# Flamingo block in one launch: the quantised rows of the feed-forward stage are transposed by DMA instead of on TensorE

### What is the reference?

```python
def act_quant(x):
    scale = 127.0 / jnp.clip(jnp.max(jnp.abs(x), axis=-1, keepdims=True), EPS)
    return jnp.clip(jnp.round(x * scale), -128.0, 127.0) / scale
def weight_quant(w):
    scale = 1.0 / jnp.clip(jnp.mean(jnp.abs(w)), EPS)
    return jnp.clip(jnp.round(w * scale), -1.0, 1.0) / scale
def bitlinear(x, w):
    return jnp.einsum('bsd,hd->bsh', act_quant(x), weight_quant(w))
def _L0_ffn_ref(x, w1, w2, w3):                      # w1, w3: [1408, 512]; w2: [512, 1408]
    h = jax.nn.silu(bitlinear(x, w1)) * bitlinear(x, w3)
    return bitlinear(h, w2)
x = x + jnp.tanh(g_xattn[0]) * _L0_xattn_ref(_layernorm(x), ...)   # attention over x and the context
x = x + jnp.tanh(g_ffn[0]) * _L0_ffn_ref(_layernorm(x), ...)
```

### What was edited?

`xq` and `hq` are transposed by DMA transfers from SBUF to SBUF that SyncE issues: one transfer for the input rows of a tile and two for its hidden rows (768 and 640 columns). The transposes on TensorE and their copies out of PSUM are left out, except for the hidden rows of the very last tile. The banks that held transposed rows become a third pair for the up-projection and a second bank for the down-projection. TensorE's order becomes the up-projection of one tile, then the down-projection of the tile before; the special order of the first and the last pair is dropped. SyncE issues the transfers and the stores of the output in one fixed order. Two semaphores, `pool_go` and `dve_go`, become one, `go`.

```diff
@@ -172,10 +173,11 @@
         PT_BANK, AV_BANK = banks[6], banks[7]
 
 
-        SPARE = banks[5], banks[6]
-        XQ_PS = banks[4][:, 0:2 * P].bitcast(bf16).rearrange("p (c t) -> p c t", c=DC)
-        H_PS = [banks[5][:, 0:4 * P].bitcast(bf16).rearrange("p (c t) -> p c t", c=8),
-                banks[6][:, 0:3 * P // 2].bitcast(bf16).rearrange("p (c t) -> p c t", c=3)]
+        UP = [(banks[4], banks[5]), (banks[0], banks[1]), (banks[2], banks[3])]
+        Y_BANK = banks[6:8]
+        HC = (range(0, 6), range(6, FC))
+        END_PS = [banks[4][:, 0:3 * P].bitcast(bf16).rearrange("p (c t) -> p c t", c=6),
+                  banks[5][:, 0:5 * P // 2].bitcast(bf16).rearrange("p (c t) -> p c t", c=5)]
 
         def k_new(bank):
             return bank[:, 0:4 * TQ].rearrange("p (e u t) -> p u e t", e=2, u=2)
...
-            with eng.Fori(0, PAIRS) as i:
-                for u in range(2):
-                    eng.wait_ge(y_ok[u], i + 1)
-                    eng.dma_start(y_t[bass.ds(2 * i + u, 1), :, :].rearrange("a p d -> (a p) d"), yb[:, u, :]).then_inc(y_out[u], 16)
+
+            def turn_x(i, u, first=False):
+                eng.wait_ge(xq_ok[u], i + 1)
+                if not first:
+                    eng.wait_ge(ab_mm[2], 2 * i + u - 1)
+                eng.sem_inc(go, 1)
+                eng.dma_start_transpose(xqT[:, u, :, :], xq[:, u, :]).then_inc(xqT_in[u], 16)
+
+            def turn_h(i, u, first=False):
+                if not first:
+                    eng.wait_ge(w2_mm[u], i)
+                for n, a in enumerate(HALVES):
+                    eng.wait_ge(hq_ok[u], 2 * i + n + 1)
+                    eng.sem_inc(go, 1)
+                    eng.dma_start_transpose(hqT[:, u, HC[n].start:HC[n].stop, :], hq[:, u, a]).then_inc(hT_in[n][u], 16)
+
+            def store_y(i, u):
+                eng.wait_ge(y_ok[u], i + 1)
+                eng.dma_start(y_t[bass.ds(2 * i + u, 1), :, :].rearrange("a p d -> (a p) d"), yb[:, u, :]).then_inc(y_out[u], 16)
+
+            for u in range(2):
+                turn_x(0, u, first=True)
+            turn_h(0, 0, first=True)
+            turn_x(1, 0)
+            store_y(0, 0)
+            turn_h(0, 1, first=True)
+            turn_x(1, 1)
+            with eng.Fori(1, PAIRS - 1) as i:
+                store_y(i - 1, 1)
+                turn_h(i, 0)
+                turn_x(i + 1, 0)
+                store_y(i, 0)
+                turn_h(i, 1)
+                turn_x(i + 1, 1)
+            store_y(PAIRS - 2, 1)
+            turn_h(PAIRS - 1, 0)
+            store_y(PAIRS - 1, 0)
+            store_y(PAIRS - 1, 1)
...
-                eng.wait_ge(xq_mm[u], i)
-                eng.sem_inc(pool_go, 1)
+                eng.wait_ge(xqT_in[u], 16 * i)
+                eng.sem_inc(go, 1)
                 eng.tensor_scalar(xq[:, u, :], xc[:, u, :], -MAGIC, 1.0, ALU.add, ALU.mult).then_inc(xq_ok[u], 1)
 
             def quant_h(i, u, halves=HALVES):
                 for n, a in enumerate(halves):
                     eng.wait_ge(hr_ok[u], 2 * i + n + 1)
-                    eng.wait_ge(h_mm[u], i)
-                    eng.sem_inc(pool_go, 1)
+                    eng.wait_ge(hT_in[n][u], 16 * i)
+                    eng.sem_inc(go, 1)
                     eng.tensor_scalar(hq[:, u, a], hid[:, u, a], -MAGIC, 1.0, ALU.add, ALU.mult).then_inc(hq_ok[u], 1)
...
@@ -521,25 +554,19 @@
                 nc.scalar.activation(xc[:, u, :], x1[:, bass.ds(2 * i + u, 1), :].rearrange("p a d -> p (a d)"),
                                      ACT.Identity, bias=nmean2[:, bass.ds(2 * i + u, 1)]).then_inc(xc_ok[u], 1)
 
-            def silu(i, u, j, first=False):
+            def silu(i, u, j):
                 c, n = HCH[j]
-                k, turn = bank_turn(u, j)
-                a = SPARE[0] if first and j == 2 else banks[k]
-                act.wait_ge(ab_mm[k], 3 * i + turn + 1)
+                act.wait_ge(ab_mm[j], 2 * i + u + 1)
                 if j == 0:
                     act.wait_ge(xdq_ok[u], i + 1)
                     act.wait_ge(hq_ok[u], 2 * i)
-                nc.scalar.activation(hid[:, u, c:c + n], a[:, 0:n], ACT.Silu,
+                nc.scalar.activation(hid[:, u, c:c + n], UP[j][0][:, 0:n], ACT.Silu,
                                      scale=xdq[:, u, 0:1]).then_inc(silu_ok[u], 1)
 
-            def xqT_copy(i, u):
-                act.wait_ge(xq_mm[u], i + 1)
-                nc.scalar.copy(xqT[:, u, :, :], XQ_PS).then_inc(xqT_ok[u], 1)
-
-            def hT_copy(i, u, n=8):
-                act.wait_ge(h_mm[u], i + 1)
-                act.wait_ge(w2_mm[u], i)
-                nc.scalar.copy(hqT[:, u, 0:n, :], H_PS[0][:, 0:n, :]).then_inc(hT_a[u], 1)
+            def end_copy():
+                act.wait_ge(end_mm[0], 1)
+                act.wait_ge(w2_mm[1], PAIRS - 1)
+                nc.scalar.copy(hqT[:, 1, 0:6, :], END_PS[0]).then_inc(end_a, 1)
 
             def round_h(i, u, halves=HALVES):
                 act.wait_ge(hmul_ok[u], i + 1)
...
+            def tile(i, u, last=False):
+                for j in range(3):
+                    silu(i, u, j)
                 if not last:
-                    center(i + 1, 0)
-                silu(i, 1, 0)
-                round_h(i, 0)
-                silu(i, 1, 1)
-                silu(i, 1, 2)
-                hT_copy(i, 0)
-                if not last:
-                    xqT_copy(i + 1, 0)
-                    center(i + 1, 1)
-                round_h(i, 1, HALVES[0:1] if last else HALVES)
+                    center(i + 1, u)
+                round_h(i, u, HALVES[0:1] if last and u else HALVES)
...
+            def tile(i, u, first=False, last=False):
+                hidden(i, u, 0)
+                hidden(i, u, 1)
                 h_max(i, u, 0)
-                hidden(i, u, (2,))
+                hidden(i, u, 2)
                 h_max(i, u, 1)
-                h_scale(i, u)
-                x_scale(i + 1, u)
-                result(i + u - 1, 1 - u)
...
                 if not first:
+                    result(i + u - 1, 1 - u)
...
@@ -1040,101 +1011,60 @@
+
+            def up(i, u, first=False):
+                pe.wait_ge(xqT_in[u], 16 * i + 16)
+                for j, (a, n) in enumerate(HCH):
+                    if first and j == 2:
+                        for s in x1_ok:
+                            pe.wait_ge(s, PAIRS)
+                    if not first:
+                        pe.wait_ge(h_ok[j], 2 * i + u)
+                    products(UP[j][0][:, 0:n], [(xqT[:, u, c, :], WQ[:, c, a:a + n]) for c in range(DC)])
+                    products(UP[j][1][:, 0:n], [(xqT[:, u, c, :], WQ[:, 4 + c, a:a + n])
+                                                for c in range(DC)]).then_inc(ab_mm[j], 1)
+
+            def down_part(u, chunks):
+                for c in chunks:
+                    ins = nc.tensor.matmul(Y_BANK[u][:, :], hqT[:, u, c, :], w2q[:, c, :], start=(c == 0), stop=(c == FC - 1))
+                return ins
+
+            def down(i, u, first=False):
+                pe.wait_ge(hT_in[0][u], 16 * i + 16)
+                if not first:
                     pe.wait_ge(y_ok[u], i)
+                down_part(u, HC[0])
+                pe.wait_ge(hT_in[1][u], 16 * i + 16)
+                down_part(u, HC[1]).then_inc(w2_mm[u], 1)
+
+            def transpose_end(n):
+                u = 1
+                pe.wait_ge(h_ok[0], NT)
+                pe.wait_ge(last_q if n else hq_ok[u], 1 if n else 2 * PAIRS - 1)
+                for c in HC[n]:
+                    ins = nc.tensor.transpose(END_PS[n][:, c - HC[n].start, :], hq[:, u, c * P:(c + 1) * P], identb[:, :])
+                ins.then_inc(end_mm[n], 1)
+
+            up(0, 0, first=True)
+            up(0, 1)
+            down(0, 0, first=True)
+            up(1, 0)
+            down(0, 1, first=True)
+            up(1, 1)
+            down(1, 0)
+            with pe.Fori(2, PAIRS) as i:
+                up(i, 0)
+                down(i - 1, 1)
+                up(i, 1)
+                down(i, 0)
+            transpose_end(0)
+            transpose_end(1)
+            pe.wait_ge(y_ok[1], PAIRS - 1)
+            pe.wait_ge(end_a, 1)
+            down_part(1, HC[0])
+            pe.wait_ge(end_b, 1)
+            down_part(1, HC[1]).then_inc(w2_mm[1], 1)
...
```

More of the change, by code:

```diff
@@ L114, in flamingo_kernel @@
         oT = [sb(f"oT_{s}", [P, 2, DC, P], f32r, half2) for s in ("hi", "lo")]
+        hqT = sb("hqT", [P, 2, FC, P], bf16, half2)
+        xqT = sb("xqT", [P, 2, DC, P], bf16, half2)
         bn2 = sb("bn2", [P, NT * 6], fp32, half2)
@@ L122, in flamingo_kernel @@
         xq = sb("xq", [P, 2, D], bf16, half2)
-        xqT = sb("xqT", [P, 2, DC, P], bf16, half2)
         hid = sb("hid", [P, 2, F], fp32, half2)
         hq = sb("hq", [P, 2, F], bf16, half2)
-        hqT = sb("hqT", [P, 2, FC, P], bf16, half2)
         yb = sb("yb", [P, 2, D], fp32, half2)
@@ L150, in flamingo_kernel @@
```

(183 more changed lines are left out.)

### What did one profiled run look like?

One profiled execution on the slowest core, in us unless ns is written; L12 is line 12 of the kernel. 1 busy time (PEld: TensorE's weight loads), 2 busy tenths in 40 slices (PEclk: granted clock), 3 DMA queues, 4 the chain that ended last, 5 costly groups with the idle time before them and its releaser, 6 DMA issues.

```text
span 455.6 us, 7203 instructions
## 1 busy us (share of the span) xinstructions
PE 407.4 (89%) x2386; PEld 309.0 (68%) x2400; DVE 238.1 (52%) x494; ACT 216.1 (47%) x313; POOL 194.9 (43%) x134
## 2 busy tenths in 40 slices
PE   2997775889999979987987998999998999999995
PEld 2976674768897867876875896888853555555542
DVE  5565054427634223322322424377768787888874
ACT  4442122214324446737737724232246777777761
POOL 1685376265558744545545543001104324243330
PEclk9999979979999997998998999999999999999999
DMA  7765955947542773582682363455200101001001
GB/s 277 249 202 160 250 181 194 242 152 259 167 160 89 215 250 121 195 266 101 230 267 99 131 193 106 147 171 166 106 1 11 38 23 46 23 23 46 23 23 69
DMA packets 19381, 64.65 MB, mean 142 GB/s; under 512 B 1876, under 2 KB 2900, under 8 KB 18980
## 3 DMA queue, kind: packets, MB, share of 16 engines
q1 hardware_dynamic: 19364, 64.43, 43.9%
HBM read 57.08 MB, written 7.34 MB: 141 GB/s over the span
## 4 chain that ended last, share of the span: by engine, by line
PE 64%; DMA 17%; issue 6%; POOL 5%; DVE 3%; ACT 3%; SPq 1%; DVEq 0%; POOLq 0%; ACTq 0%
PE bank L915 58%; DMA vraw<-ctx 11%; POOL v_lo L339 3%; DMA ffn_raw<-wffn 3%; DMA ffn_raw<-woT 3%; PE bank L1069 1%; PE bank L972 1%; POOL v_hi L337 1%; PE bank L955 1%; DVE hid L789 1%; ACT hid L547 1%; PE bank L922 1%; DVE hamax L798 1%; PE bank L1080 1%; PE bank L1028 1%
## 5 line engine op out<-in xcount | busy, mean ns | idle before, releaser
L915 PE MATMUL bank<-ffn_ternary,xqT 128*128 128x512 bf16 (+1 forms) x334 | 70.5, 361 | 1.1 <-DVE hid L789 1.0
L337 POOL TENSOR_SCALAR v_hi<-vraw 125x1536 fp32r<-125x1536 f32 x16 | 23.8, 1485 | 87.6 <-DMA vraw<-ctx 67.7
L362 POOL TENSOR_SCALAR hq<-hid 128x768 bf16<-128x768 f32 (+1 forms) x27 | 20.8, 781 | 85.7 <-ACT hid L547 85.7
L339 POOL TENSOR_TENSOR v_lo<-vraw,v_hi 125x1536 fp32r<-125x1536 f32 x16 | 55.7, 3480 | 1.3
L915 PEld LDWEIGHTS bank<-ffn_ternary,xqT 128*128 128x128 bf16 x336 | 32.2, 98 | 33.8 <-issue 2.4
L332 POOL TENSOR_TENSOR kT_lo<-kraw,kT_hi 128x1500 fp32r<-128x1500 f32 x16 | 50.1, 3134 | 1.3
L915 PE MATMUL bank<-xT_hi,wk_hi 128*128 128x224 f32 x128 | 36.4, 285 | 5.3 <-DVE qT_lo L634 5.3
L915 PE MATMUL bank<-kT_hi,qT_hi 128*112 128x488 f32 x64 | 28.1, 440 | 12.9 <-issue 12.0
L330 POOL TENSOR_SCALAR kT_hi<-kraw 128x1500 fp32r<-128x1500 f32 x16 | 25.2, 1577 | 29.9 <-PE bank L915 18.8
L789 DVE SCALAR_TENSOR_TENSOR hid<-bank,xdq,hid 128x512 f32<-128x512 f32 (+1 forms) x42 | 29.4, 703 | 16.4 <-ACT hid L532 15.7
L915 PE MATMUL bank<-xT_hi,wq_hi 128*128 128x224 f32 x128 | 36.5, 285 | 1.5 <-DVE xT_lo L628 1.5
(11 more groups left out here) (131 smaller groups left out, 1029.4 us busy)
## 6 DMA issues: line engine op xcount, KB each, us to landing
ffn_raw<-wffn SPq DMA_DIRECT2D x24, 704.0 KB, 10.5
kraw<-ctxT SPq DMA_DIRECT2D x16, 750.0 KB, 8.1
vraw<-ctx SPq DMA_DIRECT2D x16, 750.0 KB
xb<-x SPq DMA_DIRECT2D x16, 224.0 KB, 6.1
o_dram<-ob SPq DMA_DIRECT2D x16, 224.0 KB, 9.7
ot<-o_dram SPq DMA_DIRECT2D x14, 256.0 KB, 2.7
x<-x SPq DMA_DIRECT2D x7, 512.0 KB, 3.9
out<-yb SPq DMA_DIRECT2D x14, 256.0 KB, 2.0
```

Source lines behind the costliest of these rows:

```text
L337: eng.tensor_scalar(vv[HI][0:CK, u, 0:3, :], vraw[:, :, :], 1.0, 0.0, ALU.mult, ALU.add).then_inc(vc_hi[u], 1)
L339: eng.tensor_tensor(vv[LO][0:CK, u, 0:3, :], vraw[:, :, :], fr(vv[HI][0:CK, u, 0:3, :]), ALU.subtract).then_inc(v_split[u], 1)
L362: eng.tensor_scalar(hq[:, u, a], hid[:, u, a], -MAGIC, 1.0, ALU.add, ALU.mult).then_inc(hq_ok[u], 1)
L915: ins = nc.tensor.matmul(dst, a, b, start=(n == 0), stop=(n == len(pairs) - 1))
```

### How long did it take before?

| | |
|---|---|
| median of 3 runs | 459.56 us (458.58 to 463.59) |
| span of the profiled execution | 455.6 us |
| TensorE matmuls busy | 407.4 us (89%) |
| VectorE busy | 238.1 us (52%) |
| ScalarE busy | 216.1 us (47%) |
| GpSimd busy | 194.9 us (43%) |
| share of TensorE in the chain that ended last | 64% |

### Faster or slower?

Run time went up by 2.6%.

The kernel became slower: 474.06 us (471.4 to 475.11) against 461.57 us for the kernel before (the three runs stated above and one more, 458.58 to 463.59). The ratio is 1.026, with a 95% interval of 1.020 to 1.032.

The account below looks back on a forecast made before the run. TensorE was taken to bound the loop; a tile falls from 7.97 to 7.49 us, 0.48 us less, some 6 us over 13 tiles, with nothing counted for start or tail, giving 454.0 us, between 446 and 473.

Parts of the forecast that it names:

- TensorE bounded the loop before: Steady feed-forward loop: a tile of 128 rows takes 7.97 us, TensorE running from one group straight into the next.
- only a part of what a long way costs is paid: Steady loop: half the way's excess over 6.92 us is paid; (8.06 + 6.92) / 2 = 7.49 us per tile.
- A misread row: TensorE's trace before: input rows' transposes hold it 0.44 us; without these and the hidden rows' 0.61 us, a tile needs 6.92 us.
- 447 us: Kernel's end if the transposing transfers land like the plain 256 KB store, which takes 2.0 us.
- the way from the end of the up-projection to the transposed rows: Each tile in the loop: 8.06 us with the transfer, where 6.92 us may pass before TensorE waits.
- Transfer: SyncE's DMA queue: 3.2 us taken for the first of three transposing transfers queued per tile; no row showed one.
- The prediction's break-even: Transposing transfer time in the loop at which the change neither gains nor loses: 4.2 us.
- Work up to the first quantised half: From the up-projection's end (364.33) to the first of two quantisations (369.19): 4.86 us, read from the kernel before.
- the strongest way to be slower: Three transposing transfers take turns, the effective one 6 us: way 10.9 us, tile 8.9 us, kernel near 472 us.

### Why was the prediction wrong?

The prediction was 454.0 us, faster; the kernel takes 474.06 us and is 2.6% slower.

**The main cause.** The transposed hidden rows come back to TensorE too late: it waits about 2.55 us in each pair of tiles, and a pair takes 17.92 us where it took 15.93 us. There are two reasons, and neither is the transfer itself. In SyncE's fixed order the transposing transfers stand behind the store of the tile before; with both transfers put ahead of the store, and nothing else changed, the kernel took 464.31 us, 9.8 us less. And ScalarE's loop now starts at the first pair of tiles, with a table load in each of its six passes; with the first pair moved ahead of the loop, and nothing else changed, it took 465.81 us, 8.3 us less. With both it took 461.13 us, 12.9 us less and the same as the kernel before (ratio 1.000, 0.997 to 1.003).

The two effects overlap by some 5 us in these times (9.8 + 8.3 - 12.9). In pairs at full clock they don't: such a pair takes 17.3 us in the changed kernel, 16.4 us with only the transfers put ahead of the store, 16.8 us with only the table load out of the loop and 15.9 us with both, and 0.9 + 0.5 = 1.4. Six pairs make 8.4 of the 12.9 us. The rest goes with TensorE's clock as far as the traces show it. Only with both causes in place did TensorE wait about 2.55 us in every pair, and in two of four pairs there its granted clock fell to 0.90 and 0.92 on average, which made these pairs 1.1 to 1.4 us longer; with the table load gone and the order kept, the wait was 2.1 us and one such fall was left in the loop, and with only the order changed the wait was 1.65 us and none was left. That either edit by itself takes away most of this loss would explain the overlap; the two traced falls are only some 2.5 us of it, and the rest was not traced.

**What was right.** TensorE bounded the loop before, and only a part of what a long way costs is paid. The way is the time from the end of a tile's up-projection to its transposed hidden rows. The prediction held that, as up- and down-projections alternate, a tile takes half of the sum of the way and of TensorE's own work on a tile. With the measured way of 9.9 us in the tile that waits, that gives (9.9 + 7.1) / 2 = 8.5 us; 8.65 us was measured at full clock and 8.96 us as the mean of four pairs. That TensorE's clock would fall in the waits had no term.

**A misread row.** Without its transposes a tile needs 7.14 us of TensorE, where the prediction had 6.92 us. It took the four transposes of the input rows for 0.44 us, from their start to the first record of the down-projection. But that row of the trace before counts 10 of the down-projection's 11 matmuls, and the eleven transposes of the hidden rows take 0.61 us, so four are worth about 0.22 us. A missing first record of 0.22 us would explain both, and 7.97 - 0.61 - 0.22 is the 7.14 us that the changed kernel shows. So the most that the change could give was 0.83 us for a tile and not 1.05 us. (Two of the prediction's totals are also a little loose: 13 tiles at 0.48 us less than 459.56 us make 453.3 us and not 454.0 us, and at 1.05 us less 445.9 us and not 447 us.)

**The step that failed: the way from the end of the up-projection to the transposed rows.** The prediction had 8.06 us: 4.86 us up to the first quantised half and 3.2 us for the transfer. In the tile of a pair in which TensorE waits it was 9.9 us (379.14 to 389.01). In the next tile of that pair, at the lower clock, it was 10.9 us (386.28, which is 381.52 plus the 4.76 us of an up-projection, to 397.13), but there the rows arrived before TensorE was free.

- Transfer: 2.7 us from issue to landing against 3.2 us. The prediction's break-even hung on this term, and it was on the safe side.
- Waiting behind the store: 1.1 us in the tile that waits and 2.4 us in the next, a term that the sum didn't have. The store waits for the result rows, which VectorE computes only after the scales of the current tile, so in SyncE's program a late, unimportant store blocked an urgent transfer. The order was to be read in the diff.
- Work up to the first quantised half: 6.0 us and 5.7 us against 4.86 us, which was taken from the kernel before as if the change left it alone. The table load is one part. In the kernel with both causes undone it is still 5.5 us (401.15, which is 396.39 plus 4.76 us, to 406.65). TensorE's transposes used to stand between the second and the third chunk of the up-projection (0.61 us) and gave VectorE time for its maximum over the first two. Now the third chunk follows at once, and more of that maximum lies in the way: before it ended 1.0 us after the up-projection (at 365.32, after 364.33), in the kernel with both causes undone 1.7 us after it (at 402.85, after 401.15). The 0.7 us between them are about the difference of 5.5 and 4.86 us. VectorE's rows of the two kernels:

```profile
364.11 1.21 DVE L798 TENSOR_REDUCE hamax<-hid 128x1 f32<-128x1024 f32 x1
```

```profile
401.63 1.22 DVE L799 TENSOR_REDUCE hamax<-hid 128x1 f32<-128x1024 f32 x1
```

The prediction named a way of 10.9 us, a tile of 8.9 us and 472 us as the strongest way to be slower. The tile and the time came out near these, but that was luck: its reason, three transfers that take turns, didn't hold. With all of them kept and issued in time the loss was gone, and the measured mean of 8.96 us has pairs at a lower clock in it.

**The table load.** In the trace it takes 1.28 us and stands ahead of the first function of every pair. The Trainium skill says in "ScalarE activation tables: per-element evaluation and per-set limits", section "Table sets in the compiler and the runtime", that the compiler places these loads block by block. The runs agree: with the loop starting at the first pair, right after ScalarE's square roots, there were six loads, one in each pass, and with the first pair ahead of the loop one load was left in the stage. Of the 1.28 us, only about 0.5 us came back in a pair at full clock.

**Where the expected gain went.** With both causes undone a tile's work for TensorE is 0.8 us shorter than before, and yet a pair takes 15.9 us as before: the way is still 8.4 us (401.15 to 409.56), and by the rule above that alone gives about 7.8 us for a tile, where 7.97 us was measured both there and before the change. When the transfers of the hidden rows were left out on top of that, so that the down-projection multiplied old rows, the kernel took 459.55 us, 1.6 us less, and TensorE waited 0.9 us in each pair for the input rows' transfer. So what TensorE saves by giving up its transposes is paid back as waiting for longer ways between the engines. What makes the input rows late was not traced further.

### What carries over to other kernels?

Work moved from a busy engine to a DMA queue is paid in latency: add up the whole way, every program in which the transfer must take its turn included, and ask of each instruction ahead of it when that one can run. Put what is urgent ahead of stores that nobody waits for. When unrolled first passes are folded into a loop, look for what the compiler then repeats in every pass.

### What did the runs show of the hardware?

In the changed kernel the time of a transposing transfer hardly depended on its size: 2.4 to 2.9 us to landing for 128 KB (input rows) and 2.6 to 2.8 us for 160 and 192 KB (hidden rows), with three of them issued one after the other. Each kept SyncE's queue for 1.2 to 1.3 us, where the store of 256 KB took about 0.34 us.

TensorE's clock did not fall after every wait of the same length: it stayed at 1.00 after waits of 2.57 us (371.65) and fell after waits of 2.58 and 2.53 us (389.01 and 407.66). From 388.9 to 393.3 us the granted clock was 0.64. What else decides it stays open here.
